# A graph layer on one core: Pool loads x first and adds beta to x only after the negative mean

**Trace summary.** How to read it: one execution, slowest core, us unless ns; L and a number is a source line. 1 busy time by engine, 2 the same in 40 slices (tenths; PEclk the granted TensorE clock), 3 DMA queues, 4 the chain that set the end, 5 groups by cost and what they waited for, 6 DMA issues and landing times.

```text
span 548.7 us, 16029 instructions
## 1 busy us (share of the span) xinstructions
PE 515.1 (94%) x3184; PEld 419.0 (76%) x3185; DVE 515.3 (94%) x2013; ACT 500.5 (91%) x1675; POOL 361.7 (66%) x408
## 2 busy tenths in 40 slices
PE   3699999999999999999999999999999999999980
PEld 2578878788788788788887777878888788788870
DVE  6889999999999999999999999999999999999952
ACT  2289999999999999999999999999999999999981
POOL 5657666667667667666676666766676677677631
PEclk9999999999999999999999999999999999999995
DMA  4356566565565555555655555555565565565311
GB/s 125 109 164 198 181 189 184 169 184 178 170 178 178 174 177 173 181 179 163 191 181 160 181 163 176 171 178 178 165 188 180 161 190 178 163 185 182 118 41 54
DMA packets 102105, 91.07 MB, mean 166 GB/s; under 512 B 13160, under 2 KB 89445, under 8 KB 102084
## 3 DMA queue, kind: packets, MB, share of 16 engines
q0 software_dynamic: 15760, 51.43, 28.5%
q1 hardware_dynamic: 86324, 39.41, 25.4%
HBM read 65.19 MB, written 25.60 MB: 165 GB/s over the span
## 4 chain that ended last, share of the span: by engine, by line
PE 87%; DVE 7%; issue 2%; ACT 1%; POOL 1%; DVEq 0%; ACTq 0%; POOLq 0%
PE agg_ps L998 22%; PE h_ps L1021 15%; PE y_ps L1031 14%; PE h_ps L1011 11%; PE h_ps L1012 8%; PE h_ps L1013 8%; PE x_ps L984 8%; DVE result L835 1%; DVE stats L758 1%; DVE x_hat L791 1%; DVE one_hot L816 1%; ACT squares L581 0%; DVE agg_lo L809 0%; PE agg_ps L911 0%; DVE mean_var L767 0%
## 5 line engine op out<-in xcount | busy, mean ns | idle before, releaser
L300 POOL TENSOR_TENSOR result<-result,x_keep 128x512 f32<-128x512 f32 x97 | 122.7, 1265 | 90.3 <-DVE result L835 90.3
L998 PE MATMUL agg_ps<-one_hot,edges 128*128 128x88 f32 (+1 forms) x1176 | 144.7, 273 | 0.1
L998 PEld LDWEIGHTS agg_ps<-one_hot,edges 128*128 128x128 f32 x1176 | 140.3, 193 | 0.4 <-issue 0.4
L1031 PEld LDWEIGHTS y_ps<-w3c,h 128*128 128x128 f32 x784 | 102.8, 191 | 48.2 <-issue 45.9
L464 POOL TENSOR_TENSOR x_keep<-x_in,beta_all 128x512 f32 (+1 forms) x98 | 127.0, 1297 | 15.4 <-issue 8.6
L835 DVE SCALAR_TENSOR_TENSOR result<-y_ps,rstd,gamma_all 128x128 f32<-128x128 f32 x392 | 109.3, 338 | 0.2
L1031 PE MATMUL y_ps<-w3c,h 128*128 128x128 f32 x784 | 103.4, 275 | 1.4 <-ACT y_ps L573 1.4
L1021 PE MATMUL h_ps<-h,w2s 128*128 128x512 f32 x196 | 104.2, 613 | 0.1
L581 ACT ACTIVATE squares<-y_ps 128x128 f32<-128x128 f32 x392 | 102.3, 280 | 0.0
L305 POOL DMA_DIRECT2D out_dram<-result x97 | 54.6, 563 | 61.3 <-POOL result L300 61.3
L530 ACT ACTIVATE x_hat<-x_in,neg_mean,rstd 128x128 f32<-128x128 f32 x196 | 85.2, 484 | 0.0
(11 more groups left out here) (108 smaller groups left out, 757.1 us busy)
## 6 DMA issues: line engine op xcount, KB each, us to landing
edges<-in_edge_attr_dram SPq DMA_DIRECT2D x588, 64.0 KB, 1.9
x_in<-in_x_dram POOLq DMA_DIRECT2D x98, 256.0 KB, 2.9
out_dram<-result POOLq DMA_DIRECT2D x97, 256.0 KB, 2.5
dst_i<-in_dst_dram SPq DMA_DIRECT2D x1, 195.3 KB
out_dram<-result SPq DMA_DIRECT2D x1, 168.0 KB
w<-in_L_gnn_W_dram SPq DMA_DIRECT2D x2, 64.0 KB, 2.4
dst_win<-in_dst_dram,row_i POOLq DMA_INDIRECT x5, 2.6
w2s<-in_L_gnn_W_dram SPq DMA_DIRECT2D x1, 64.0 KB, 2.6
```

The lines of the kernel that those rows point to most:

```text
L300: eng.tensor_tensor(r, r, kept(t), ALU.add).then_inc(s_out, 1)
L998: last = pe.matmul(sums[:, :, q:q + n], edges[:, t.ring(EDGE_BUFS), w, :], hots[:, w, :, 0:n], start=True, stop=True)
L1031: last = pe.matmul(y[:, r * P:(r + 1) * P], h2[:, t.ring(PAIR), r * P:(r + 1) * P], w3c[:, :], start=False, stop=(r == ROWS - 1), skip_gro ...
```

**Timings so far.**

| What | Value |
| --- | --- |
| Median of 3 runs | 551.32 us |
| Profiled execution: its time, its span | 550.34 us, 548.7 us |
| Busy share of the span: PE, DVE, ACT, POOL | 94%, 94%, 91%, 66% |
| From 200 to 300 us, busy: PE, DVE, ACT, POOL | 99.09, 98.47, 97.69, 69.02 us |
| From 100 to 500 us: negative means, their mean | 77, 396 ns |
| From 100 to 500 us: POOL idle before L300, until DVE's L835 | 64.1 us |
| From 100 to 500 us: POOL idle before the store L305 | 52.3 us |

**Computes.**

```python
h = jnp.maximum(_layernorm(x, axis=-1), 0.0)
agg = segment_sum(edge_attr_128, dst, num_segments=50000)
h = jnp.concatenate([h, agg], axis=-1)
h = relu(h @ W1 + b1)        # 256 -> 128
h = relu(h @ W2 + b2)        # 128 -> 128
h = h @ W3 + b3              # 128 -> 128
out = x + _layer_norm(h, ln_gamma, ln_beta)   # (h - mu) * rsqrt(var + eps) * gamma + beta
```

**Modification.** Pool's turn in the fast path gets a new order. The load of x is issued ahead of the addition of beta, and that addition waits until VectorE has signalled the negative mean of the group 2 ahead. The new function is called in the fast path alone.

```diff
+            def wait_for_scaling(t):
+
+                if not there(t):
+                    return
+                pool.wait_ge(s_nmean, t.g + 1)
+
...
                 def turn(at):
                     wait_for_slot(at(LOAD_X_AHEAD))
+                    load_x(at(LOAD_X_AHEAD))
+                    wait_for_scaling(at(2))
                     keep_x(at(3))
-                    load_x(at(LOAD_X_AHEAD))
                     if not is_last(at(-2)):
                         add_and_store(at(-2))
```

**After the run.** New time over old: 1.0017, so close to no change.

The kernel with the change takes 552.61 us (median of 16 runs, 551.57 to 553.62) beside 551.64 us for the kernel before in the same comparison (551.00 to 552.49). The ratio is 1.0017, 95% interval 1.0009 to 1.0025: about 1 us slower. The profiled execution took 552.79 us, its span is 551.2 us.

What follows compares the result with a forecast made beforehand. A loop through Pool and VectorE was taken to bound the kernel: 5.22 us per group before, 5.23 us after, with 0.03 us over 98 groups counted as 3 us more. Forecast 553 us, range 544 to 561.

Steps and rivals of the forecast that it cites:

- the old period was a loop closed by the held negative mean: Pool and VectorE: negative mean held until Pool's addition of beta ends; scaling, wake-up, both additions and store issue sum to 5.22 us.
- the freed time would be paid at the normalised rows: VectorE's normalisation: held until 0.34 us after Pool's later second addition, so the some 0.23 us won are paid there.
- The sum of the new loop: Pool and VectorE after the change: wake-up, two additions, rest of normalisation, VectorE up to and including negative mean, 5.23 us.
- The longer wake-up: Pool's wake-up, put at 0.31 us: one more register step in it would make the loop a little worse.
- The gain at the first hold: VectorE's negative mean, no longer held by Pool's addition of beta, shrinks to about 0.16 us, freeing some 0.23 us.
- The prediction's own two sums: Loop through Pool and VectorE: 5.22 us per group before the change, 5.23 us after it.
- the 0.03 us per group: Added period of the loop through Pool and VectorE, said to give 3 us over 98 groups.
- the scaling would not be held: VectorE's scaling beside Pool's addition: reads PSUM like the subtraction that is not held, so it keeps its length.
- the prediction's strongest way to the other side: Second hold shorter than read; TensorE and ScalarE, 98 to 99% busy, set about 5.12 us, 544 us; faster had chance 0.33.

**Why the prediction was right.**

The main cause, outright: the period of this kernel is a loop through Pool and VectorE, made by two holds, and the change trades one for the other. Before, VectorE's negative mean was held until Pool's addition of beta ended (mean 396 ns, free 130 ns). After, Pool's addition to the result ends later behind the scaling, and VectorE's normalised rows, which are held until that end, come later by as much. From start to start 0.172 us per group were won at the first and 0.179 us lost at the second, with 0.012 us more in the scaling: 5.225 against 5.243 us per group in one profiled execution of each (5.204 against 5.215 us without the turn in which Pool stands still ahead of a load), and 552.61 against 551.64 us measured (ratio 1.0017, 1.0009 to 1.0025).

**That the old period was a loop closed by the held negative mean: right.** With the load of x put ahead of the addition of beta and no wait added, the addition of beta started 0.23 us before the negative mean in the turn read, which then took 1.08 us, and the kernel took 613.68 us. That Pool can be the one that waits shows only near the two ends of the kernel before, where VectorE's one-hot instruction, which reads two SBUF tiles, starts ahead of Pool's addition of beta:

```profile
31.48 0.70 DVE L816 TENSOR_TENSOR one_hot<-local_node,dst_loc 128x528 f32<-128x528 f32 x1
31.66 1.67 POOL L464 TENSOR_TENSOR x_keep<-x_in,beta_all 128x512 f32<-128x512 f32 x1 [2.57 <-DVE x_hat L791]
```

Started 0.18 us behind the one-hot instruction, that addition takes 1.67 us; started 0.31, 0.47 and 0.60 us behind it in other turns there, 1.54, 1.37 to 1.38 and 1.29 to 1.30 us; from 100 to 500 us, where the two do not meet, 1.28 us on average.

**That the freed time would be paid at the normalised rows: right.** They went from 426 to 520 ns each, and end 0.34 us after Pool's addition before and after the change. With the load's issue put between Pool's two additions they took 1.70 us for the two, and the kernel 613.41 us in one run. With the addition of beta cut to one row of four and a fixed tile of zeros as the operand of the second addition, so that this started right behind the scaling, they took 0.60 us and the kernel 531.98 us.

The Trainium skill, "SBUF — State Buffer", section "Who interferes with whom", says that a VectorE instruction with two SBUF inputs contends with a GpSimd instruction that reads SBUF, that one in a mode that uses two ports contends with GpSimd, that the one issued first has the shared ports for its whole length, and that with at most one SBUF input and outside those modes there is no contention. The traces agree for two SBUF inputs: the negative mean reads two SBUF tiles, and it ended 0.04 us after Pool's addition of beta in the turn read of the kernel before and 0.02 us after it in the turn with the load put first. On the order they agree where the starts lie well apart, by 0.18 us in the two lines with the one-hot instruction and by 0.23 us in the turn with the load put first. Where they lie closer, the recorded starts do not decide: with the load between Pool's additions the normalised rows started at 311.23, 0.05 us ahead of Pool's addition, and were held all the same. In which mode the normalisation ran, no run here shows; that it ended behind Pool's addition, they do.

**The sum of the new loop: right, to 0.01 us, and that close by luck.** Forecast were 5.23 us per group: wake-up 0.31, beta 1.29, addition 1.26, rest of the normalisation 0.34, VectorE up to the negative mean 1.87, negative mean 0.16. Measured over the steady groups were 0.37, 1.27, 1.23 (the additions overlap a little), 0.34, 1.90 and 0.13: 5.24 us. The terms were off by up to 0.06 us, in both directions, and the errors cancel. All rows also came from one turn: the program's loop holds four turns that repeat, of 5.14, 5.31, 5.24 and 5.14 us before the change and 5.07, 5.40, 5.24 and 5.16 us after it, and the turn read, of 5.25 us, happens to lie near the mean. The longer wake-up (0.34 us of the 0.37 without the stalled turn) was named as a risk, and it is worth its length: with Pool released by a signal that VectorE gives 0.11 us earlier, the wake-up fell from 0.37 to 0.28 us, the period from 5.24 to 5.15 us, and the kernel took 545.34 us.

**The gain at the first hold was sized too high.** The 0.23 us expected compare with 0.266 us in the duration of the negative mean but with 0.172 us on the way to the scaling. A held instruction hides the start of the next: on average the scaling started 0.077 us before the held negative mean ended, and 0.017 us after the free one. The forecast of 553 us lay 1.7 us above the 551.32 us that it started from; measured were 1.0 us (0.5 to 1.4). The prediction's own two sums, 5.22 us per group for the old loop and 5.23 for the new, give 1 us over 98 groups; the 0.03 us per group that it multiplies to 3 us are not their difference, and no run shows them. It gave a slower kernel a chance of 0.47, so that the side came out right is luck in part too.

**That the scaling would not be held: right.** It reads y from PSUM and lasts 345 ns beside Pool's addition of beta, 336 ns before.

**That TensorE and ScalarE would stop a gain near 5.12 us, the prediction's strongest way to the other side: wrong.** Both kept their work per group in the run with the short addition of beta, and the period was 4.99 us. TensorE's busy share, 99.09 of 100 us before, was no limit; the page's chain of waits, which put 87% of the span on TensorE before and 90% after, did not name the loop either. Why a delay of 0.2 us per group hardly shows as idle time of TensorE was not tested.

**What to carry to other kernels.**

When two engines hold each other, look for the loop that the holds close, and add it up from start to start: moving one instruction away from a collision helps only if what it is moved in front of does not run into the next one. Pool at 66% busy had no slack where it mattered, because its work there stood in the loop; the issue of a load in the wrong place cost 11%. A high busy share, or a chain of waits that names the busiest engine, does not show that this engine sets the time; shortening a small piece of the suspected loop does.

**What the runs showed of the hardware that was not expected.**

- Pool's wake-up goes with what its sequencer has to work out between the wait and the instruction. An addition with a computed buffer address started 0.28 us after the scaling's end on average in the kernel before; one with a fixed tile started 0.08 us after it in the turn read, and 0.10 us on average with one stalled turn in it. The trace has register steps of 32, 35 and 46 ns at the line of the first on Pool's sequencer, and none at that of the second; no run changed these steps alone.
- A load put ahead of Pool's addition of beta without a wait, or between its two additions, adds more than its issue (0.54 and 0.55 us) to the period: 5.94 us per group against 5.23 in the first case, 5.90 us against 5.24 in the second.
